# Four gates in each of the second attention's first two batches, and the first stack ahead of the swaps

**Profile.** The page is one execution under the profiler, slowest core; times in us unless marked ns, Lnnn a source line. Parts: engine busy times, 40 slices in busy tenths (PEclk is TensorE's granted clock), DMA queues, the critical chain, the costliest instruction groups (busy, mean ns, idle before and its releaser), DMA issues. The chain is left out here.

```text
span 874.9 us, 17804 instructions
## 1 busy us (share of the span) xinstructions
PE 825.8 (94%) x6578; PEld 443.7 (51%) x6578; DVE 632.0 (72%) x955; ACT 627.2 (72%) x1217; POOL 378.6 (43%) x370
## 2 busy tenths in 40 slices
PE   5699999999999999999999999888889999999997
PEld 2334343434343444448999989432235455445554
DVE  6769989999989999903334346969775857675664
ACT  3659889898989999873333323477877887888885
POOL 4102323224544544204666645151365765676400
PEclk9559999999999999999999999999989999999999
DMA  7805736250505000027877454249999999999920
GB/s 230 293 13 212 246 105 220 82 200 31 195 27 197 30 27 30 20 70 241 239 238 234 160 170 145 48 97 145 159 98 112 110 126 130 115 112 121 123 33 25
DMA packets 81337, 113.92 MB, mean 130 GB/s; under 512 B 14466, under 2 KB 58372, under 8 KB 78820
## 3 DMA queue, kind: packets, MB, share of 16 engines
q1 hardware_dynamic: 74084, 94.53, 53.7%
q0 software_dynamic: 6352, 17.86, 6.2%
q10 hardware_dynamic: 816, 0.39, 0.2%
HBM read 55.92 MB, written 33.57 MB: 102 GB/s over the span
## 5 line engine op out<-in xcount | busy, mean ns | idle before, releaser
L1080 DVE TENSOR_REDUCE a_nmax<-quad 128x2 f32<-128x1024 f32 x256 | 299.7, 1215 | 24.8 <-PE quad L648 24.2
L848 ACT ACTIVATE a_probs<-bank 128x512 f32<-128x512 f32 x340 | 192.0, 602 | 19.8 <-PE bank L661 14.3
L1990 ACT ACTIVATE a_late<-quad 128x512 f32<-128x512 f32 x320 | 164.0, 614 | 25.8 <-PE quad L1758 25.7
L678 PE MATMUL av<-a_probs,a_va 128*32 128x256 f32 x2048 | 163.8, 393 | 1.6 <-ACT a_osb L855 1.6
L2152 DVE SCALAR_TENSOR_TENSOR a_late<-a_late,const 128x1024 f32<-128x1024 f32 (+1 forms) x80 | 99.8, 1248 | 62.3 <-ACT a_late L1990 62.2
L661 PE MATMUL bank<-q_stack,k_stack 25*128 25x512 f32 x340 | 137.4, 503 | 0.0
L648 PE MATMUL quad<-k_stack,q_stack 24*128 24x512 f32 x512 | 132.9, 519 | 4.8 <-DVE a_nmax L1080 2.8
L848 ACT ACTIVATE a_probs<-misc 128x512 f32<-128x512 f32 x172 | 103.6, 602 | 13.8 <-PE bank L661 8.9
L1453 DVE TENSOR_TENSOR m_hid<-m_act,quad 128x512 f32<-128x512 f32 x55 | 37.7, 687 | 74.6 <-PE quad L108 73.1
L661 PEld LDWEIGHTS bank<-q_stack,k_stack 25*128 25x128 f32 x340 | 54.3, 184 | 73.6 <-issue 46.2
L535 POOL DMA_INDIRECT sorted_rows<-x_rows,a_slot x64 | 62.3, 974 | 65.5 <-PE av L678 61.2
(11 more groups left out here) (329 smaller groups left out, 1307.0 us busy)
## 6 DMA issues: line engine op xcount, KB each, us to landing
spread<-a_parts SPq DMA_DIRECT2D x48, 256.0 KB, 3.0
q_stack<-a_parts SPq DMA_DIRECT2D x96, 128.0 KB, 7.2
k_stack<-a_parts SPq DMA_DIRECT2D x96, 128.0 KB, 7.7
q_stack<-packed_weights SPq DMA_DIRECT2D x25, 384.0 KB, 3.5
q_stack<-spread SPq DMA_DIRECT2D x7, 1024.0 KB, 5.2
k_stack<-spread SPq DMA_DIRECT2D x7, 1024.0 KB, 7.6
wu<-packed_weights SPq DMA_DIRECT2D x14, 384.0 KB, 3.9
sorted_rows<-in_shape_constants POOLq DMA_DIRECT2D x5, 1040.0 KB, 6.6
```

Source lines behind the costliest of these rows:

```text
L678: last = pe.matmul(av[STRIP * j:STRIP * (j + 1), at], va[b % 2][:, kt, GH * j + c, :], probs[:, (GH * s + j) % PROBS, at], start=(kt == 0 ...
L848: act.activation(probs[:, (GH * s + j) % PROBS, :], bank_of(n)[:, :], ACT.Exp, scale=scale).then_inc(unit_read, 1)
L1080: dve.tensor_reduce(nmax[quad % 2][:, at:at + 2 * TT:TT], max_pair(n), AX_X, ALU.max, negate=True).then_inc(max_free, 1)
L1990: act.activation(probs[:, (4 * ROUNDS * b + n) % 12, :], quad[:, n % 4, :], ACT.Square, bias=1.0, scale=0.25)\
```

**Starting point.**

| what | us |
|---|---|
| median of 3 runs | 873.59 |
| lowest and highest | 873.45, 884.6 |
| profiled execution, its time | 876.55 |
| its span | 874.9 |
| TensorE matmul busy in the span | 825.8 (94%) |
| VectorE, ScalarE, GpSimd busy | 632.0, 627.2, 378.6 |
| tenth swap's first DMA issued | 585.79 |
| wait for its swap, in the chain that ended last | 13.36 |

**Computes.**

```python
def taylor_exp(x):
    ...
    return jnp.concatenate([ones, x / rrd, x2 / rd], axis=-1)
...
A = jnp.tril(jnp.einsum('bhnd,bhmd->bhnm', qf, kf))
y = jnp.einsum('bhnm,bhme->bhne', A, v)
...
for _ in range(NUM_CYCLES):
    tf = _coupling_net(out, ...)
    coupling = BASE_COUPLING + adaptive_range * (0.7 * gf + 0.3 * tf - 0.5) * 2.0
    out = out + coupling * _twist(out)
...
xn = _layernorm(x, axis=-1)
s = _L1_attn_ref(xn, ...)
g = _silu(_L1_ffn_ref(xn, ...))
x = x + s * g
```

**Patch.** The gates are opened in place, in the network's result tile. Four are done in the attention's first batch and four in the second, at rounds 2, 5, 6 and 8; their transposes go to the bank of the later projections (`misc2`), and those projections and the gates wait for each other's readers. In SyncE's program the whole first half of the first stack stands ahead of the first swap of the second cycle (the ninth), and the rows of its second half take the places between the following swaps.

```diff
@@ -1543,7 +1543,6 @@
         probs = of_late(12 * T, a=12)
         vext = [of_late(TT * NCOMP, a=TT) for i in range(2)]
         yn, so = (of_late(T, a=TT) for n in range(2))
-        gate = [a.rearrange("p t c -> p (t c)") for a in (yn, so)]
         osb = [a[:, 0:2, :] for a in S["out"]]
         earlier = [a[:, 2:4, 0:NCOMP] for a in S["out"]]
         den = sb("den", [P, 2, H])
@@ -1587,6 +1586,7 @@
         STACK = 16 * 2 * len(PAIRS)
         EARLY = ((0, 1), (2,), (3,), (), (4, 5), (6,), (7,))
         LAST = (6, 7)
+        GATE_AT, GATED = (2, 5, 6, 8), 4
 
         def out_bank(n):
 
@@ -1607,6 +1607,10 @@
 
         ROUNDS = 10
         QK_AT, CAST_AT, GATHER_AT, TURN_AT, PROJECT_AT, VALUES_AT = (1, 4, 7, 9), (2, 5, 8, 9), (2, 3), 5, 6, 8
+
+        def gates_before(n, u):
+
+            return GATED * n + sum(at <= u for at in GATE_AT)
 
         def qk_at(n):
 
@@ -1662,10 +1666,11 @@
                 sp.dma_start(swapped[D2:C, t, :], now(n)[0:D2, :]).then_inc(swap_in[t], 16)
 
             for n in range(ALL):
+                if n == B:
+                    stack(0, 0, 0)
                 swap(n)
-                if B <= n < B + 2 * len(PAIRS):
-                    half, row = divmod(n - B, len(PAIRS))
-                    stack(0, 0, half, (row,))
+                if B <= n < B + len(PAIRS):
+                    stack(0, 0, 1, (n - B,))
             stack(1, 1, 0)
             stack(1, 1, 1)
             for i in range(B):
@@ -1706,7 +1711,8 @@
 
             def sum_earlier(b, par):
                 wait(pool, v_read, 3 * b + 3)
-                pool.wait_ge(gated, B)
+                if b < 2:
+                    pool.wait_ge(gate_mm, GATED * (b + 1))
                 wait(pool, c_mm, 2 * (b - 1))
                 pool.tensor_tensor(earlier[par][:, 0, :], vext[par][:, 0, :], vext[par][:, 1, :], ALU.add).then_inc(summed, 1)
                 wait(pool, summed, 2 * b + 1)
@@ -1736,6 +1742,8 @@
 
                 wait(pe, qk_read, 4 * b + k)
                 to = S["misc"] if b < 2 else misc2
+                if 2 <= b <= 3:
+                    wait(pe, gate_read, gates_before(b - 2, qk_at(b - 2)[k]))
                 pe.matmul(to[:, :], w[:, half * P:(half + 1) * P], S["xnT"][:, T * b:T * (b + 1)], start=True, stop=True).then_inc(qk_mm, 1)
 
             def values(b, par):
@@ -1781,7 +1789,6 @@
                     wait(pe, o_read, 2 * b + 2)
                     wait(pe, summed, 2 * b + 2)
                 else:
-                    wait(pe, gate_read, B)
                     wait(pe, prod_done, b)
                 for k in range(2):
                     t = 2 * pair + k
@@ -1806,20 +1813,20 @@
                                      start=True, stop=True)
                 last.then_inc(pr_mm, 1)
 
-            def turn_gate(t):
+            def turn_gate(t, n, u):
                 pe.wait_ge(gated, t + 1)
                 wait(pe, gate_read, t)
-                wait(pe, qk_read, 8)
+                wait(pe, qk_read, 4 * (n + 2) + sum(at < u for at in qk_at(n)))
                 for m in range(TT):
-                    last = pe.transpose(S["misc"][:, m * P:(m + 1) * P], gate[t % 2][:, m * P:(m + 1) * P], S["ident"])
+                    last = pe.transpose(misc2[:, m * P:(m + 1) * P], out[t // GROUP][:, t % GROUP, m * P:(m + 1) * P], S["ident"])
                 last.then_inc(gate_mm, 1)
 
             def main(i, par, n):
                 for u in range(ROUNDS):
                     for j in range(GH):
                         score(i, par, u, j)
-                    if n == 0 and u >= 2:
-                        turn_gate(u - 2)
+                    if n <= 1 and u in GATE_AT:
+                        turn_gate(GATED * n + GATE_AT.index(u), n, u)
                     if u >= 2:
                         weigh(i, par, u - 2)
                     elif n >= 1:
@@ -1993,6 +2000,8 @@
             def read_o(b, par, half):
                 wait(act, av_mm, ROUNDS * b + 5 * half + 5)
                 wait(act, c_mm, 2 * (b - 1))
+                if b < 2:
+                    wait(act, gate_mm, GATED * b + half + 1)
                 act.activation(osb[par][:, half, :], av[:, :], ACT.Copy).then_inc(o_read, 1)
 
             def read_yT(b):
@@ -2001,10 +2010,9 @@
                 act.activation(yT[:, :], misc[:, :], ACT.Copy).then_inc(yt_read, 1)
 
             def open_gate(t):
-                wait(act, updated[0], ALL // 2)
-                wait(act, updated[1], ALL // 2)
-                wait(act, gate_mm, t - 1)
-                act.activation(gate[t % 2], out[t // GROUP][:, t % GROUP, :], ACT.Silu).then_inc(gated, 1)
+                wait(act, updated[t % 2], (ALL - B + t) // 2 + 1)
+                tile = out[t // GROUP][:, t % GROUP, :]
+                act.activation(tile, tile, ACT.Silu).then_inc(gated, 1)
 
             def main(i, par, n):
                 for u in range(ROUNDS):
@@ -2012,8 +2020,8 @@
                     if n == 0 and u == 0:
                         for c in EARLY[SLOTS]:
                             read_qk(c // 4, c % 4)
-                    if n == 0 and 1 <= u < 1 + B:
-                        open_gate(u - 1)
+                    if n <= 1 and u + 1 in GATE_AT:
+                        open_gate(GATED * n + GATE_AT.index(u + 1))
                     if u == 1 and n >= 1:
                         read_o(i - 1, 1 - par, 1)
                     if u == 6:
@@ -2180,6 +2188,7 @@
 
             def result(b):
                 wait(dve, pr_mm, b + 1)
+                dve.wait_ge(gate_read, b + 1)
                 dve.tensor_tensor(prod[:, :, :], S["misc"][:, :].rearrange("p (t c) -> p t c", t=TT), S["s"][:, TT * b:TT * (b + 1), :], ALU.mult).then_inc(prod_done, 1)
                 wait(dve, prod_done, b + 1)
                 wait(dve, so_out, 16 * b)
@@ -2196,8 +2205,8 @@
                             dve.memset(vext[k][:, :, C:NCOMP], 1.0).then_inc(filled, 1)
                         dve.wait_ge(filled, 4)
                         read_v_rows(0, 0)
-                    if n == 0 and u >= 2:
-                        read_gate(u - 2)
+                    if n <= 1 and u in GATE_AT:
+                        read_gate(GATED * n + GATE_AT.index(u))
                     if n <= 5 and u in cast_at(n):
                         cast(i + 2, cast_at(n).index(u))
                     if u in GATHER_AT and n >= 1:
@@ -2210,7 +2219,7 @@
 
             def read_gate(t):
                 dve.wait_ge(gate_mm, t + 1)
-                dve.tensor_copy(S["s"][:, TT * t:TT * (t + 1), :], S["misc"][:, :].rearrange("p (m c) -> p m c", m=TT)).then_inc(gate_read, 1)
+                dve.tensor_copy(S["s"][:, TT * t:TT * (t + 1), :], misc2[:, :].rearrange("p (m c) -> p m c", m=TT)).then_inc(gate_read, 1)
 
             dve.tensor_scalar(vare, mean_var[:, :, 1], EPS_LN, None, ALU.add).then_inc(g_vec, 1)
             dve.wait_ge(g_act, ROOTED)
```

**Outcome.** The edit cost 1.2% of the run time.

The kernel became slower. Over 10 runs of each the median went from 876.47 to 887.45 us; the ratio is 1.0125 with a 95% interval of 1.0083 to 1.0166. Some executions fall in a slower state with a lower granted clock; medians here are over all runs, ratios over the others alone. The profiled execution after took 889.31 us, its span is 887.7 us; before, the span was 874.9 us.

What follows compares the result with a forecast made beforehand. It took a chain through TensorE, ScalarE, VectorE and swap transfers to bound the network, and TensorE from 690 us on. Gates -2, shared bank +1 and late swaps +1 summed to 0: 873.5 us, range 869.5 to 877.5.

Steps and rivals of the forecast that it cites:

- The step on the late swaps: SyncE in the network: the tenth swap leaves some 13 us late behind a row awaiting the fourth split; net 1 us lost.
- The failed terms: Network products needing the late swaps: the later of two pairs 4 us late, partly given back, net 1 us lost.
- an emptier queue: Further on in the network: VectorE's 1.60 us standstill and the last swap's wait give time back, leaving net 1 us lost.
- The giving back: Network, after the late pair: the emptier transfer queue returns time at VectorE's 1.60 us standstill and the last swap's landing.
- the two terms: Gates in the second attention: 2 us of TensorE idle time saved in the first batch, 1 us charged in the second.
- The sum: Whole kernel: gates' saving, shared bank's charge and late swaps' net loss, -2 + 1 + 1 = 0, so 873.5 us, no change.
- +1 for the order: SyncE's new order in the network: late swaps delay products, the emptier queue gives time back, net 1 us lost.
- -1 for the gates: Gates in the second attention: 2 us saved in the first batch against 1 us charged in the second for the shared bank.
- The strongest way to the slower side: Late swaps shift every remaining network product without being given back: 4 us lost, 2 saved, 1 charged, 876.5 us.
- Its premise: Second attention: from 690 us on TensorE is 24.97 of every 25 us busy, so only what comes before can give time.

**Why the prediction was wrong.**

**The main cause of the slower time.** SyncE's new order puts the first row of the stack's second half, which cannot go before the fourth split, ahead of the tenth swap, and then a row ahead of each swap up to the fifteenth. With that order alone, and the old gates, the kernel took 1.0079 times as long as before (1.0041 to 1.0118), and the network's stretch from its first product to its last update went from 54.91 to 63.29 us; with the whole change it is 62.60 us. With the new gates in the old order it was 54.81 us. So 7.7 of the 11 us that the change lost are lost in the network, by the order.

**The step on the late swaps was seen, and its size was off.** The prediction said that the tenth swap would leave some 13 us late because SyncE issues in order and the row waits for the split. It left 15.4 us late by the profile's clock, 13.2 counted from the network's first product. The failed terms are the two numbers behind it. Of two pairs of products that it named, at 600.92 and 616.76 us before, the later was to be 4 us late, and an emptier queue was to give 3 us back, 1 us net. Counted from the first product, the pair started at 616.76 - 581.23 = 35.5 us before and at 626.48 - 583.38 = 43.1 us after: 7.6 us late. The product just ahead of that pair was 10.2 us late (29.0 and 39.2 us). Behind the pair the lateness grew to 9.4 us: two pairs of products took 3.20 us each, where before they took 1.28 and 2.24 us, as they now ran beside splits on GpSimd. It fell by 1.7 us where VectorE had stood still for 1.60 us before, and at the last update it was 7.7 us. So what came back did no more than pay for what the pairs lost.

**What set the size.** Not the wait alone. With SyncE held at the same place until 599.72 us, but no rows among the swaps behind it, the network took 54.53 us: the swaps then left every 1.28 us and caught up. In the kernel before, rows stood among the swaps too, but the swaps had gone early enough for that. Only late swaps with rows among them cost: they reach their products 3.6 to 3.8 us apart, while before a pair of products followed a pair in 600.92 to 604.24 us, 1.7 us for each. That the transfers set this pace, not SyncE's issuing, shows in their latency: SyncE issued a row and a swap, two transfers each, every 2.6 us, and a swap's time from issue to landing grew from 6.10 to 10.00 us in the chain of waits. An estimate agrees: after the change rows alone moved at 111 GB/s and swaps alone at 233, so the 256 KB of a row take 2.4 us and those of a swap 1.1, together 3.5 us. The Trainium skill, on the page "DMA: Bandwidth & Descriptors", section "Queues, rings and completion order", says that each transfer engine takes descriptors in the order of its ring. The growing latency of swaps behind rows agrees with it.

**The burst ahead of the ninth swap costs nothing.** With the second half's rows put six swaps further back and the first half's twelve transfers left in front, the network took 54.61 us (54.91 before).

**The giving back.** The prediction took 1.60 us of idle time and the last swap's landing in the chain of waits as time that a freer queue returns. With the second half's rows six swaps later the idle time of 1.60 us was gone, and still the network gained only 0.3 us: the next pair of products began 50.1 us after the first one, before 50.4, as VectorE now waited 1.14 us for ScalarE. An end of a wait in the chain is not time to be had back when the next reason to wait ends right behind it.

**The gates: neither of the two terms held.** The prediction took 2 us of TensorE's idle time in the first batch as saved and charged 1 us in the second, 1 us gained. In the profile of the change the first batch, up to its round 8, went from 25.97 to 24.85 us, which is 1.1 us for three gates of about 0.6 us that had left it. TensorE's idle time there did not fall: 3.54 us, before 3.36 (it waited 1.9 us for VectorE ahead of its first weighing, and 1.5 us at the second of two gates in neighbouring rounds). Besides, the lower clock held longer into the batch: its second weighing took 1.94 us at a clock of 0.50, before 1.06 us at 1.00. In three other kernels with the new gates the idle time was 2.59 to 3.15 us there, so at most 0.8 us of the 2 were saved. The second batch went from 30.14 to 34.18 us, 4.0 us longer: three gates more in that stretch, 3 x 0.6 = 1.8 us, and idle time of 2.65 us, before 0.58. Of it 1.79 us are the wait at its gate of round 6, for a VectorE copy held up by a late transfer. Over all, the attention behind the network took 3.0 us longer, where the prediction had 1 us less. All four profiles with the new gates agree, 3.0 to 4.5 us longer from the last update to the end; with the old gates and the new order it was 0.0. The ratios of times are less sure: 1.0003 (0.9959 to 1.0047) with the new gates alone, and 1.0050 and 1.0043, with both ends of their intervals above 1, where the rows of the second half stood further back. These ratios stand for 0.3 to 4.4 us, with intervals wider than that, so the size of the gates' share stays open.

**The sum.** 7.7 us against +1 for the order and 3.0 us against -1 for the gates make 10.7 us where the sum was 0. The strongest way to the slower side had been put at 876.5 us, 3 us more than the forecast. It took the late swaps at 4 us and the idle time saved by the gates for granted, and both were off. The forecast also stood on 873.59 us, the median of three runs; beside the change the kernel before took 876.47 us. Its premise that TensorE is 24.97 of every 25 us busy from 690 us on holds up to 815 us; the next two stretches of 25 us have 24.85 and 23.88.

**What to carry to other kernels.**

In a program that issues in order, a transfer that waits for a late producer holds all that stand behind it, so it goes behind whatever is needed sooner. A late start was free here when those behind it could follow fast; it cost when bulk transfers stood among them, so ask at which pace they will arrive, and not only when the first leaves. Work moved into a batch that had little idle time (0.58 us here) is paid in full there. Two steps that hand one bank to and fro between engines waited 1.5 and 1.8 us here in neighbouring rounds: without more rounds between them, the lateness of the reader becomes the writer's.

**What the runs showed that was not expected.**

Transfers of the same 128 KB are not alike. With rows alone in the queue, 665.98 to 675.98 us after the change, the transfer engines moved 111 GB/s at a share of 1.17 by the profile's count; where swaps alone left back to back, in the kernel in which SyncE waits at the tenth swap and the rows stand further back, they moved 175 GB/s at a share of 0.82:

```profile
600.00:606.00 6.00, 5.22 (x21) 1.39 (x15) 6.00 (x12) 5.09 (x9) 0.00 (x0) 1.00 0.82 175
```

For the same share a row moves 111/1.17 = 95 GB/s and a swap 175/0.82 = 213 GB/s, so a row takes more than twice a swap's time in the queue. In 625 to 630 us after the change, with swaps alone in a full queue, it was 233 GB/s at a share of 1.06. The rows are pieces of 512 bf16 values that go to 16 partitions, the swaps of 512 f32 values that go to 64; which of the two makes the difference was not tried.

A product on VectorE (128x512 f32) takes 0.68 us, and 1.64 us beside GpSimd's splits. In the six profiles all 23 products of the network that overlapped an operation of a split took 1.64 us, and none of the 121 others did.

In two of the four kernels with the new gates the granted clock fell to 0.83 in the window of 10 us where TensorE had stood for the gate, and that batch was 2.3 to 2.7 us longer than in the other two; 0.7 to 1.2 us of that is more idle time of TensorE (3.39 and 3.55 us in the batch, 2.65 and 2.40 in the others). What decides in which runs the clock falls was not tried.
